# Bias parts on VectorE while x loads, norms of the first third on their own, value products of the last step moved, and a last chunk by tiles with scatters of 128 rows

### What is the reference?

```python
v = ln_c(x)                                  # norm over the channels of each pixel
a = abs(v); q = floor(255 * (a - min) / (max - min))      # per channel, over all pixels
high, low = abs(ifft2(fft2(q) * masks))      # few low frequencies are kept or removed
query = Wq @ high + bq;  value = Wv @ v + bv
x = x + value + value * mask(query)          # mask: maxima of the queries
t = ln_t(tokens(x))                          # 9216 tokens
w = t @ wr + br;  sel = top_k(w, 4608)[:4607]
y = gelu(t[sel] @ w1 + b1) @ w2 + b2         # only for the 4607 chosen tokens
out = tokens(x) + t;  out[sel] += y * w[sel]
```

### Which lines change?

Five edits. (1) The biases are loaded by ScalarE's DMA queue, and VectorE splits them in five instructions, ahead of the statistics, in place of ten of GpSimd. (2) For step 0, statistics, moments and norms of the first third are made first, and then those of the two others. (3) The value products of the last step: the first is moved to the end of stage 1, the second behind the coefficient products, the third stays in the first step of stage 3. (4) The last scatter has 128 rows; its 128th index is a copy of that of tile 12, row 127, a chosen token that is gathered, computed and written a second time with the same values. (5) The last chunk writes its four tiles to four banks, makes each result as its tile is done, and scatters each by itself.

```diff
 
...
-for name, width in (("ident", P), ("sel_0", P), ("sel_1", P), ("mask_0", 3), ("mask_1", 3), ("mask_b", 3), ("part", 1), ("magic", 1)):
+for name, width in (("ident", P), ("last", 1), ("sel_0", P), ("sel_1", P), ("mask_0", 3), ("mask_1", 3), ("less", 2), ("part", 1), ("magic", 1)):
...
             sp.dma_start(wv_s[:, :, :], wv.rearrange("(h p) n -> p h n", p=P)).then_inc(first_in, 16)
-            sp.dma_start(bias_f[:, 0:C], bq).then_inc(bias_in, 16)
-            sp.dma_start(bias_f[:, C:2 * C], bv).then_inc(bias_in, 16)
...
-            def bias_split():
-
-                def step(*ins):
-                    ins[-1].then_inc(bias_parts, 1)
-                    steps[0] += 1
-                    pool.wait_ge(bias_parts, steps[0])
-
-                steps = [0]
-                pool.wait_ge(bias_in, 16 * 2)
-                pool.wait_ge(first_in, 16 * 3)
-                step(pool.tensor_copy(part_b[0], bias_f[:, :]))
-                step(pool.tensor_tensor(resid_b[0], bias_f[:, :], part_b[0], ALU.subtract))
-                step(pool.tensor_copy(part_b[1], resid_b[0]))
-                step(pool.tensor_tensor(resid_b[1], resid_b[0], part_b[1], ALU.subtract))
-                step(pool.tensor_copy(part_b[2], resid_b[1]))
-                step(*[pool.tensor_scalar(p_, p_, const("mask_b")[0:3, n:n + 1], None, ALU.mult) for n, p_ in enumerate(part_b)])
-                step(pool.tensor_tensor(part_b[0], part_b[0], part_b[1], ALU.add))
-                pool.tensor_tensor(bias_s[:, :], part_b[0], part_b[2], ALU.add).then_inc(bias_parts, 1)
-
-            bias_split()
...
 
-            def scatter(b, short=False, js=range(TPC)):
+            def scatter(b, js=range(TPC)):
                 for j in js:
-                    n = KEEP - P * (FT - 1) if short and j == TPC - 1 else P
-                    pool.indirect_dma_start(out[:, :], bass.IndirectOffsetOnAxis(idx_put[0:n, b, j:j + 1].bitcast(u32), 0),
-                                            res[0:n, j, :], None).then_inc(scat[b], 16)
+                    pool.indirect_dma_start(out[:, :], bass.IndirectOffsetOnAxis(idx_put[:, b, j:j + 1].bitcast(u32), 0),
+                                            res[:, j, :], None).then_inc(scat[b], 16)
...
-                        for jj in range(2):
-                            pool.wait_ge(s5_res, 2 * (THIRDS * f + b) + jj + 1)
-                            scatter(b, short=True, js=(2 * jj, 2 * jj + 1))
+                        for j in range(TPC):
+                            pool.wait_ge(s5_res, 2 * (THIRDS * f + b) + j + 1)
+                            scatter(b, js=(j,))
...
 
-            def sd1_of(k):
+            def sd1_of(k, cs=slice(0, TPS)):
                 act.wait_ge(s1_stats, N1 * k + 4)
-                act.activation(small[:, 1, :], small[:, 0, :], ACT.Sqrt).then_inc(s1_sd, 1)
+                act.activation(small[:, 1, cs], small[:, 0, cs], ACT.Sqrt).then_inc(s1_sd, 1)
 
             def normalise(k, b):
-                if b == 0:
+                if isinstance(k, int) and k == 0:
+                    if b == 0:
+                        act.wait_ge(s0_norm, 1)
+                    elif b == 1:
+                        act.wait_ge(s1_norm, 1)
+                elif b == 0:
                     act.wait_ge(s1_norm, k + 1)
                 if not isinstance(k, int) or k >= 1:
...
 
-            sd1_of(0)
-            for b in range(THIRDS):
-                stage1(0, b, held=b >= 1, kept=b >= 2)
+            act.dma_start(bias_f[:, 0:C], bq).then_inc(bias_in, 16)
+            act.dma_start(bias_f[:, C:2 * C], bv).then_inc(bias_in, 16)
+            act.dma_start(bias_m[:, :], const_f[0:3, CF["less"][0]:CF["less"][1]]).then_inc(bias_in, 16)
+
+            act.wait_ge(s0_stats, 4)
+            act.activation(small[:, 1, 0:TPC], small[:, 0, 0:TPC], ACT.Sqrt).then_inc(s0_sd, 1)
+            stage1(0, 0, held=False, kept=False)
+            sd1_of(0, cs=slice(TPC, TPS))
+            hold_v(0, 0)
+            normalise(0, 1)
+            stage1(0, 2)
             with act.Fori(1, STEPS - 1) as k:
                 for b in range(THIRDS):
...
             hold_v(STEPS - 1, 2)
+            keep_value(STEPS - 1, 0)
 
 
...
                     hold_q(k, b)
-            keep_value(STEPS - 1, 0)
+            keep_value(STEPS - 1, 1)
 
...
                             squares_of(k, b + 1)
-                            if isinstance(k, int) and k == 0:
-                                keep_value(STEPS - 1, b + 1)
+                            if isinstance(k, int) and k == 0 and b == 0:
+                                keep_value(STEPS - 1, 2)
...
                     ins = dve.bn_stats(stats[:, TPC * b + j, :], rows[:, b, bass.ds(TPC * k + j, 1), 0:C].rearrange("p k n -> p (k n)"))
-                if b == THIRDS - 1:
+                if isinstance(k, int) and k == 0 and b == 0:
+                    ins.then_inc(s0_stats, 1)
+                elif b == THIRDS - 1:
                     ins.then_inc(s1_stats, 1)
 
-            def norm(k):
-                rstd(k, s1_stats, N1, s1_sd, free=None if isinstance(k, int) and k == 0 else THIRDS * k)
-                dve.scalar_tensor_tensor(small[:, 5, :], mean, -1.0, small[:, 4, :], ALU.mult, ALU.mult).then_inc(s1_norm, 1)
+            def norm(k, cs=slice(0, TPS)):
+                rstd(k, s1_stats, N1, s1_sd, free=None if isinstance(k, int) and k == 0 else THIRDS * k, cs=cs)
+                dve.scalar_tensor_tensor(small[:, 5, cs], mean[:, cs], -1.0, small[:, 4, cs], ALU.mult, ALU.mult).then_inc(s1_norm, 1)
 
             def extremes(k, b):
...
-                statistics1(0, b)
-            moments(0, EPS_C, s1_stats, N1)
-            norm(0)
-            dve.wait_ge(bias_parts, 8)
+            def bias_split():
+
+                dve.wait_ge(bias_in, 16 * 3)
+                dve.tensor_copy(part_b[0], bias_f[:, :]).then_inc(bias_parts, 1)
+                dve.wait_ge(bias_parts, 1)
+                dve.scalar_tensor_tensor(resid_b[0], part_b[0], bias_m[:, 0:1], bias_f[:, :], ALU.mult, ALU.add).then_inc(bias_parts, 1)
+                dve.wait_ge(bias_parts, 2)
+                dve.tensor_copy(part_b[1], resid_b[0]).then_inc(bias_parts, 1)
+                dve.wait_ge(bias_parts, 3)
+                dve.scalar_tensor_tensor(resid_b[1], part_b[1], bias_m[:, 1:2], resid_b[0], ALU.mult, ALU.add).then_inc(bias_parts, 1)
+                dve.wait_ge(bias_parts, 4)
+                dve.tensor_copy(bias_s[:, :], resid_b[1]).then_inc(bias_parts, 1)
+
+            bias_split()
+            third, others = slice(0, TPC), slice(TPC, TPS)
+            statistics1(0, 0)
+            moments(0, EPS_C, s0_stats, N1, cs=third)
+            rstd(0, s0_stats, N1, s0_sd, cs=third)
+            dve.scalar_tensor_tensor(small[:, 5, third], mean[:, third], -1.0, small[:, 4, third], ALU.mult, ALU.mult).then_inc(s0_norm, 1)
+            statistics1(0, 1)
+            statistics1(0, 2)
+            moments(0, EPS_C, s1_stats, N1, cs=others)
+            norm(0, cs=others)
             stage1(0)
             with dve.Fori(1, STEPS - 1) as k:
...
 
+            def last_results():
+                c = THIRDS * FSTEPS - 1
+                place_idx(FSTEPS - 1, THIRDS - 1, ahead=False)
+                dve.wait_ge(scat[THIRDS - 2], 16 * TPC * FSTEPS)
+                dve.wait_ge(s5_base, c + 1)
+                for j in range(TPC):
+                    dve.wait_ge(s5_y, 2 * c + j + 1)
+                    dve.scalar_tensor_tensor(res[:, j, :], ps[:, LAST_BANKS[j], 0:C], got[THIRDS - 1][:, j, C + 3:C + 4],
+                                             got[THIRDS - 1][:, j, 0:C], ALU.mult, ALU.add).then_inc(s5_res, 1)
+
...
             dve.tensor_copy(idx_get[:, :, :].rearrange("p b j -> p (b j)"), idx[:, 0:TPS]).then_inc(s5_idx, 1)
+            dve.scalar_tensor_tensor(idx[:, FT - 1:FT], idx[:, TPS - 1:TPS], const("last"), idx[:, FT - 1:FT], ALU.mult, ALU.add).then_inc(s4_idx, 1)
...
                 stage5(0, b)
...
                     stage5(f, b)
-            for b in range(THIRDS):
-                stage5(FSTEPS - 1, b, one=b + 1 < THIRDS, two=b + 2 < THIRDS)
+            for b in range(THIRDS - 1):
+                stage5(FSTEPS - 1, b, two=b + 2 < THIRDS)
+            last_results()
...
             transpose1(0, 0)
-            pe.wait_ge(bias_parts, 8)
+            pe.wait_ge(bias_parts, 5)
...
             transpose1(STEPS - 1, 2)
+            value(STEPS - 1, 0)
...
                 pe.matmul(ps[:, i, 0:C], const(f"sel_{i}")[0:3 * NFUN, :], sums, start=True, stop=True).then_inc(s2_coef, 1)
-            value(STEPS - 1, 0)
...
-                    if isinstance(k, int) and k == 0 and b + 1 < THIRDS:
-                        value(STEPS - 1, b + 1)
+                    if isinstance(k, int) and k == 0 and b == 0:
+                        value(STEPS - 1, 2)
...
 
+            def second_tile(o, b, j):
+                for t in range(HT):
+                    js = slice(j * P, (j + 1) * P)
```

(68 more changed lines are left out.)

### What did one profiled run look like?

One profiled execution on the slowest core, in us unless ns is written; L12 is line 12 of the kernel. 1 busy time (PEld: TensorE's weight loads), 2 busy tenths in 40 slices (PEclk: granted clock), 3 DMA queues, 4 the chain that ended last, 5 costly groups with the idle time before them and its releaser, 6 DMA issues.

```text
span 628.2 us, 8414 instructions
## 1 busy us (share of the span) xinstructions
PE 487.5 (78%) x2648; PEld 359.9 (57%) x2648; DVE 432.6 (69%) x1103; ACT 255.0 (41%) x401; POOL 156.8 (25%) x141
## 2 busy tenths in 40 slices
PE   0699999487999999999000025899999999999970
PEld 0466666365455554445000014689989989989970
DVE  4578776797214599999968894897776776776310
ACT  2477778465534456677233300342232232232100
POOL 3300000000315465445200003402352352252050
PEclk9999999789999999999655555799999999999995
DMA  9950000001104578899796201200120120120010
GB/s 288 286 189 0 0 0 1 0 1 51 34 17 74 111 135 236 240 212 285 208 284 260 107 1 33 69 0 19 51 68 20 48 69 26 44 68 25 9 59 9
DMA packets 33914, 57.15 MB, mean 91 GB/s; under 512 B 3670, under 2 KB 24284, under 8 KB 33756
## 3 DMA queue, kind: packets, MB, share of 16 engines
q1 hardware_dynamic: 20444, 37.80, 17.4%
q0 software_dynamic: 13440, 18.96, 15.0%
HBM read 33.00 MB, written 23.74 MB: 90 GB/s over the span
## 4 chain that ended last, share of the span: by engine, by line
PE 60%; DVE 22%; issue 6%; DMA 4%; POOL 3%; DVEq 2%; ACT 1%; SPq 0%; ACTq 0%; POOLq 0%
PE ps L1346 16%; PE ps L1332 16%; PE ps L1171 16%; PE ps L1167 3%; DVE stats L869 3%; DVE arena L892 3%; PE ps L1183 3%; DMA rows<-in_x 2%; DVE vabs L804 2%; DVE qmax L843 2%; PE ps L1300 2%; DVE rows L860 1%; PE ps L1313 1%; DVE arena L985 1%; DVE arena L988 1%
## 5 line engine op out<-in xcount | busy, mean ns | idle before, releaser
L452 POOL TENSOR_TENSOR arena<-arena 128x512 f32<-128x512 f32 x36 | 47.4, 1406 | 167.5 <-ACT arena L592 167.5
L658 ACT ACTIVATE act_out<-ps,b_s 128x512 f32<-128x512 f32 x72 | 49.4, 688 | 89.9 <-PE ps L1332 89.9
L1171 PE MATMUL ps<-wv_s,arena 128*128 128x256 f32 x288 | 84.2, 416 | 0.0
L1171 PE MATMUL ps<-wq_s,arena 128*128 128x256 f32 x288 | 82.1, 406 | 0.7 <-ACT arena L600 0.7
L475 POOL DMA_INDIRECT got<-token_table,idx_get x36 | 37.1, 1031 | 182.1 <-DVE res L1118 97.2
L1346 PE MATMUL ps<-w_hi,hid_hi 128*128 128x256 f32 x288 | 81.4, 283 | 0.0
L1346 PE MATMUL ps<-w_lo,hid_hi 128*128 128x256 f32 x288 | 80.8, 281 | 0.0
L1346 PE MATMUL ps<-w_hi,hid_lo 128*128 128x256 f32 x288 | 80.8, 281 | 0.0
L1332 PE MATMUL ps<-ln_hi,w_hi 128*128 128x512 f32 x144 | 57.8, 401 | 1.2 <-ACT ln_hi L664 0.8
L1171 PEld LDWEIGHTS ps<-wv_s,arena 128*128 128x128 f32 x288 | 50.3, 194 | 13.1 <-issue 0.7
L1332 PE MATMUL ps<-ln_lo,w_hi 128*128 128x512 f32 x144 | 57.6, 400 | 0.0
(11 more groups left out here) (166 smaller groups left out, 885.1 us busy)
## 6 DMA issues: line engine op xcount, KB each, us to landing
token_table<-rows SPq DMA_DIRECT2D x18, 520.0 KB, 3.9
rows<-in_x SPq DMA_DIRECT2D x18, 512.0 KB, 5.4
rows<-in_x POOLq DMA_DIRECT2D x18, 512.0 KB, 8.4
out_tokens<-vabs SPq DMA_DIRECT2D x18, 512.0 KB, 6.3
arena<-in_inv_basis SPq DMA_DIRECT2D x18, 256.0 KB, 2.9
w_raw<-in_w SPq DMA_DIRECT2D x2, 1024.0 KB, 6.2
arena<-in_fwd_basis SPq DMA_DIRECT2D x1, 1242.0 KB, 8.1
got<-token_table,idx_get POOLq DMA_INDIRECT x36, 2.9
```

The lines of the kernel that those rows point to most:

```text
L452: pool.tensor_tensor(squares[h][:, 0, :], squares[h][:, 0, :], squares[h][:, 1, :], ALU.add).then_inc(s3_sum, 1)
L658: act.activation(act_out[:, t % 4, :], ps[:, 2 + t % 2, :], ACT.Gelu_apprx_tanh, bias=b1_s[:, t:t + 1]).then_inc(s5_gelu, 1)
L1171: ins = pe.matmul(o, lhs[:, h * CHUNK + j * P:h * CHUNK + (j + 1) * P], w[:, h, :], start=False, stop=h == HALVES - 1)
```

### What were the times without the change?

| | |
|---|---|
| time, median of 3 runs | 635.44 us (634.11 to 635.88) |
| profiled execution: its own time, its span | 629.88 us, 628.2 us |
| busy: PE, DVE, ACT, POOL | 78%, 69%, 41%, 25% |
| chain that ended last, by engine | PE 60%, DVE 22%, issue 6%, DMA 4%, POOL 3% |
| VectorE's first statistics begin, released by the DMA of x | 5.07 us |
| norms of all three thirds ready on VectorE | 12.83 us |
| idle of PE at the first product, released by POOL's bias parts | 4.8 us |
| PE busy in 164 to 180 us, in 180 to 184, in 200 to 220 | 16.0 of 16, 3.31 of 4, 20.0 of 20 us |
| DVE busy in 220 to 300 us, PE in the same | 76.4, 75.1 of 80 us |
| last matmul ends | 608.2 us |
| last DMA packets end, between | 621 and 622 us |

### Did it help?

Faster: a run takes 2.7% less time than it did.

The changed kernel takes 617.69 us (median of 4, 613.89 to 618.79) where the kernel before takes 634.78 us (median of 4 with the one run taken beside it). The ratio is 0.973, with a 95% interval of 0.967 to 0.979: faster, by about 17 us. The forecast was 619 us.

A forecast was written before the change was run, and what follows sets the result against it. The prediction saw separate limits at the start, the value products on a full TensorE in stage 3, and the last scatter's landing: 1.4 + 5.8 + 9.4 = 16.6 us, from 635.4 to 618.8 us; predicted 619 us, range 615 to 625.

The forecast's parts named there:

- The end: Last scatter: 128 rows and scatters beginning one tile earlier make it land at 612.2 instead of 621.6 us, 9.4 us less.
- The value products: Before stage 2: TensorE's 8.06 us idle takes a value product, leaving one less in stage 3's first step, 5.8 us.
- VectorE and DMA would not take the lead back: Stage 3: VectorE and DMA, near their limits, start from those queries and should move along, keeping the 5.8 us.
- The start: TensorE's second transposes: 0.8 us from the bias wait plus 0.6 us from earlier norms, 1.4 us in all.
- norms that come earlier: Start: norms of four tiles instead of twelve; VectorE's bias split eats most of the gain, 0.6 us left.

### Why was the prediction right?

The forecast of 619 us, from a sum of 16.6 us, met 617.69 us. The main cause of the gain is the row count of the last scatter, and the second is the value product that left TensorE's full stretch. Alone on the kernel before, the first took off 7.5 us and the second 5.0 us. What follows rests on eight traces: the kernel before, the changed kernel (twice), and five variants of the two.

**The end (forecast 9.4 us; traces 9.2 us).** The prediction read that the last scatter, of 127 rows, took 10.9 us to land and 2.55 us to issue, and put the row count down as the reason. With 127 rows put back alone, the changed kernel took 624.8 us, and its span ended 17.1 us after the last issue in place of 9.1. The reason is divisibility, not size: a scatter of 112 rows (one run) landed in 2.6 us, one of 127 in 10.5 us, the second half of it with a DMA share of 0.06, what one engine of sixteen gives. Not all of the price is that engine's: GpSimd's own time was 2.55 us in place of 0.97, and 512 small packets in place of 32 came first. The Trainium skill's page "DMA: Bandwidth & Descriptors", section "Why a DMA increments its semaphore by 16 and not by 1", says that, but for some direct copies, the number of engines is the largest one up to 16 that divides the slowest dimension of both sides, and that 127 partitions get one engine; by that rule 127, a prime, gets 1 and 112 and 128 get 16, and the traces agree for this indirect scatter. No other row count was run. The row count made 8.4 of the 9.2 us between the profiles (17.5 and 9.1 us from the last issue to the end); the division into tiles made 0.84 us, the time from the last result to the last scatter, 2.43 us before and 1.59 after.

**The value products (forecast 5.8 us; 5.7 us at equal clock).** From the coefficients' product to the second query product the kernel before took 28.93 us, and the changed kernel 24.67 or 27.67 us, with 3.4 or 10.2 us of it at the lower clock. These two give 0.44 us per microsecond of low clock, and so about 23.2 us without any: 5.7 us less than before. The dip itself was not forecast; it comes below. With the products in their old places the same distance is 28.93 us without low clock and 32.03 us with 6.8 us of it, nearly the same price: 3.10 / 6.8 = 0.46. The forecast that VectorE and DMA would not take the lead back was right: from the second query product to the last result it is 426.2 to 427.2 us in all eight traces, whether that product starts at 174 or at 182 us. The move alone, measured at 5.0 us, had 3.4 us at the lower clock in its profiled execution, and 4.25 us between the two marks.

**The start (forecast 1.4 us; traces about 1.9 us, and partly by another way).** The prediction took GpSimd's bias parts as what the second transposes waited for and priced that wait at 0.8 us, and it took 0.6 us more, an estimate, for norms that come earlier. In the profiled pair the second transposes came 0.82 us earlier, all of it from the bias wait: the second third was normalised at 20.94 us before and at 20.95 us after, so the 0.6 us was nothing there. But that is one execution of three with the old start: in the two others the bias was ready first, and these transposes waited for ScalarE's tokens, until 22.6 us. There the norms were late because instructions of VectorE lasted until GpSimd's split instruction ended, such as 1.03 and 1.14 us in place of 0.16. So the split cost time through VectorE, not only through the wait for its result. The mean start of the second transposes is 22.3 us in three traces with the old start and 20.4 us in five with the new one. The Trainium skill's page "GPSIMD Engine Reference", section "Specifications", says that GpSimd's SBUF interfaces are shared with VectorE and that the contention is with instructions that have two SBUF inputs or run in a two-port mode; both of these stretched instructions have two inputs, and the trace agrees. A third, with one input and 12 elements per partition, took 0.60 us beside GpSimd's cast; no run shows which mode it ran in. Norms for the first third alone, and the bias split on VectorE, were not separated by a run.

**What the prediction put at nothing: the clock.** In the profiled execution of the change the granted clock was at 0.50, the lower of TensorE's two levels (1.2 and 2.4 GHz), for 10.2 us from 162 us on, the stretch where the product had been taken out, and at 0.44 us each that took 4.5 us of the gain: 11.2 us between the profiles, 15.7 us without it. It was not the moved product's doing: with the products back in their old places (622.7 us) the clock fell for 6.8 us in the same stretch, and with the products alone moved for 3.4 us. TensorE had idled for 0.7 to 1.1 us ahead of this stretch in all eight traces, with a dip or without, after a stage 2 in which it was about three quarters busy. Both traces without a dip have the old start and the old places, but that is two executions; what sets the dip stays open.

Timed executions show a spread of the same size. Of six of the changed kernel on one chip, four took 612.4 to 615.5 us with a mean granted clock of 0.908 to 0.911, and two took 618.5 us with 0.902; the profiled one of the pair took 618.79 us with 0.902. Of seventeen of the kernel before on that chip, the five of at most 630.2 us have 0.899 to 0.905 and the four above 635 us have 0.894 to 0.896. So the kernel before, too, has executions with more time at the lower clock than its profiled one of 629.88 us, which has 0.902; in which stretch, no trace shows.

A low clock cost time only where TensorE set the pace. In stage 2 VectorE released its matmuls, and from the first of them to the coefficients' product it is 28.0 us in all eight traces, with 3.4 to 6.8 us at the lower clock behind the first.

**The sum.** At equal clock the three parts come to 1.9 + 5.7 + 9.2 = 16.8 us in the traces; the medians differ by 17.1 us, and the repeat of the changed kernel gave 16.3 us by its ratio. The three parts were priced rightly to within half a microsecond, and their order, end before products before start, is what the runs show. That the sum also met the difference of the times was in part luck: it holds if the lower clock costs both kernels about the same in their timed executions, which the prediction didn't ask, and in the profiled pair, where it cost 4.5 us in one kernel alone, the gain was 11.2 us.

### What carries over to other kernels?

Ask of the last transfer of a kernel how many engines carry it: a DMA share of 1/16 and a landing four times that of its likes give it away, and here a duplicated row cost less than a row too few. A product taken off a full engine was worth its whole length, as there was idle time elsewhere to put it in and all that followed kept its distance from that engine's work; check that with the distance between two marks, one behind the moved work and one at the end. Before two profiles are subtracted, sum the time at the lower clock in each, in the stretches where TensorE sets the pace.

### What did the runs show of the hardware?

- An indirect scatter of 127 rows of 1 KB took 10.2 to 10.9 us to land, the second half of it with a DMA share of about 0.06, and 2.55 us of GpSimd's time; 128 rows took 2.4 us and 0.97 us; 112 rows 2.6 us and 0.94 us.
- VectorE's instructions on 12 elements per partition took up to 1.15 us beside GpSimd's on 512, and 0.16 us without.
- A microsecond at the lower granted clock cost 0.44 to 0.46 us in stage 3, where TensorE was full, and nothing measurable in stage 2, where VectorE released its matmuls.
- The clock record has 1.00 from the start on in every trace, but eight transposes took 1.94 us at 20.95 us and 1.04 us at 30.60 us in the changed kernel, and four value products 2.08 us at 23.15 us, as long as at 163.94 us, where the record has 0.50. This lasted until 24 to 31 us, differently in each trace; up to there the durations tell the level, not the record.
